# Attribute tiles ahead of both loops, and the edges' bias moved into the third stage, in a graph network on one core

## The chip, the cores and the metric

The kernel runs on one core of one Trainium2 chip. The metric is the time of one execution on the device, in microseconds (us). The time before is the median of three runs; the profile is of one further execution.

## The reference

2,500 nodes of 256 values, 40,000 edges sorted by their target node `dst`, with 128 and 64 attributes for each edge. Two graph-attention layers (four heads, then one head, each with a self loop for every node) are followed by an edge network, whose messages are summed by node and normalised.

```python
def gat_conv(x, src, dst, W, a_s, a_d, b, heads, ch):
    h = (x @ W).reshape(-1, heads, ch)
    al_s = jnp.einsum('nhc,hc->nh', h, a_s)
    al_d = jnp.einsum('nhc,hc->nh', h, a_d)
    e = jax.nn.leaky_relu(al_s[src] + al_d[dst], NEG_SLOPE)
    m = jax.ops.segment_max(e, dst, num_segments=N)
    ex = jnp.exp(e - m[dst])
    denom = jax.ops.segment_sum(ex, dst, num_segments=N)
    alpha = ex / denom[dst]
    out = jax.ops.segment_sum(alpha[:, :, None] * h[src], dst, num_segments=N)
    return out.reshape(-1, heads * ch) + b
...
node_proj = node_h @ W_node + b_node
m1 = node_proj[src] * (dist @ W_dist + b_dist)
m2 = edge_h @ W_edge + b_edge
m = jnp.tanh(jnp.concatenate([m1, m2], axis=1) @ W_comb)
h = jax.ops.segment_sum(m, dst, num_segments=N_NODES)
h = h / jnp.linalg.norm(h, axis=1, keepdims=True)
...
h = jnp.maximum(_layernorm(x, axis=-1), 0.0)
x = x + _L0_gnn_ref(h, edge_index, ...)      # gat_conv, relu, gat_conv
h = jnp.maximum(_layernorm(x, axis=-1), 0.0)
x = x + _L1_gnn_ref(h, edge_attr_128, edge_attr_64, src, dst, ...)
```

## The kernel before

**Tiles.** Nodes lie in 20 tiles of 128 (`NT`), edges in 313 tiles of 128 (`ET`), taken as 157 pairs (`PAIRS`). A loop over edges has 176 steps (`STEPS`, 157 + 19: a pair is visited again where a node tile begins in it), eight to an iteration (`TURN`, 22 iterations). Of these iterations the first 19 (`ROLLED`) are a hardware loop, and the others are written out.

**Stages.** `attention_layer` runs once for each layer. `project_nodes` multiplies the node tiles by the weights, and writes a table of rows to DRAM. `prepare_edges` stands beside the first projection: it builds the lists of steps and the one-hot columns of the edges (`hot`), and its `find_starts` finds each node's first edge. `edge_weights` makes the softmax weights of all edges (`step_ex`). `sum_messages` is the loop over edges. After both layers a third projection writes the table for `edge_network`, in a block of its own.

**A step of `sum_messages`.** POOL gathers two tiles of rows for each pair (L258) into a ring of 40 pairs. Gather t from 80 on waits until step t/2 - 20 is summed; 40 gathers of the first layer and 46 of the second (`NOW_A`, `NOW_B`) are issued in `edge_weights` already, six of the first layer's even ahead of the spreads (L1691). VectorE makes the one-hot of the edges' targets (L1606; L1618 in the second layer, with the weights in it), multiplies the message rows by their weights in the first layer (L1613), and adds a step's sums to the node tile (L1596). TensorE multiplies one-hots by rows (L1573, four records a step). Into these steps, which have TensorE to share, the edges' own part of the third stage is worked: step v turns attribute tile v with two transposes (L1542), ScalarE copies it (L1501), TensorE multiplies it with a bias product of 256 columns (L1550), the edge product (L1551) and the distance product (L1552), ScalarE copies the result (L1509), and SP stores it to `parts_dram` (L1466). SP loads the attributes by groups of four tiles (`Attributes.load`), and the last, short tile by itself (`load_last`). The first layer works 160 tiles, the second 153.

**Ahead of the loops.** At the end of `edge_weights` TensorE transposes the weights of the edges (L1252 in the first layer), ScalarE takes the exponent for the self loops (L1201), and VectorE multiplies all nodes' rows by it in bulk (L1382), copies the transposed weights (L1386) and releases both loops (`ex_used`). In the second layer the maxima are first picked for the nodes by 20 products in four PSUM banks (`pick_nodes`). The last iteration of the second loop also adds `b2` to the 20 tiles of x.

**`edge_network`.** For each pair: POOL gathers two tiles (L1792), SP loads the parts (L1772), VectorE multiplies them (gate, L1889), TensorE turns the product (L1838), ScalarE copies it (L1802), TensorE combines it (L1845), VectorE adds the edges' part (L1895), ScalarE takes tanh (L1808), VectorE places a one-hot (L1902), TensorE scatters (L1856) and VectorE adds (L1910). Behind the last step stand Square (L1827), reduce (L1934), Sqrt (L1829), the reciprocal, 20 updates of x (L1941) and the output (L1780, L1783).

The order on each engine is that of the code; engines meet through semaphores.

## Time and profile before

| what | value |
|---|---|
| time, median of 3 runs | 1549.22 us (1547.3 to 1549.3) |
| the profiled execution's own time | 1550.8 us |
| its span, mean granted clock | 1549.1 us, 0.925 |
| TensorE / weight loads / VectorE / POOL / ScalarE busy | 79% / 62% / 62% / 65% / 32% |
| first projection; its edge weights; its loop | 0 to 61; 61 to 195; 196 to 568 us |
| second projection; its edge weights; its loop | 570 to 599; 599 to 681; 681 to 1059 us |
| third projection; its loop; the end | 1060 to 1093; 1105 to 1529; 1529 to 1549 us |
| mean of one: copy turned L1501, copy parts L1509 | 0.379, 0.491 us |
| mean of one: one-hot L1606, product L1613, add L1596 (first loop) | 0.415, 0.718, 0.423 us |
| from a gather's issue to its landing, median, first and second layer | 3.6, 3.9 us |

The span reaches from the first to the last instruction that the profiler saw; the time of the execution is a little longer. Busy shares are means over stages with different bounds. Times of single instructions come from the profiled execution; the start in a row of a timeline is counted from the span's start, and a row with a count (x4) stands for so many instructions on end.

### The profile page before, as it was taken

Reading aid. Unit: us, or ns where it says so; the run is one execution under the profiler, and the core shown is the slowest. Engines: PE = TensorE matmul, PEld = TensorE weight load, DVE = VectorE, ACT = ScalarE, POOL = GpSimd, SP = SyncE. Lnnn points to the kernel's source line nnn. Section 1 sums busy time; section 2 is a strip of 40 time slices with the busy share of each in tenths; the row PEclk is TensorE's granted clock in tenths of the full one; section 3 lists DMA queues with packets and bytes.
Section 4 is the critical chain, followed back from the end, with each engine's and each line's share of the span. In section 5 each row is a group of like instructions: output and inputs, shape, how many; then the busy total and the mean of one; then the engine's idle time right before and its main releaser. Section 6 shows DMA issues by size and latency. Waiting matters only on the chain. (4 is left out here: it accounts for less than half of the span.)

```text
span 1549.1 us, 31175 instructions
## 1 busy us (share of the span) xinstructions
PE 1228.0 (79%) x7734; PEld 955.2 (62%) x7735; DVE 954.3 (62%) x2286; ACT 502.9 (32%) x1111; POOL 1012.8 (65%) x1049
## 2 busy tenths in 40 slices
PE   2592199998888986759899998985688888888884
PEld 2492077776666775647777777763466666666663
DVE  8899466665555654574444444458466666666667
ACT  1790033333333322013333333312333333333331
POOL 5277776777777617775777777720577777777740
PEclk9796589999999997679999999997899999999997
DMA  7624378887777814467888788830677677777632
GB/s 203 200 69 142 85 206 239 248 254 232 222 221 221 232 58 101 107 197 212 239 239 237 231 242 237 240 99 7 193 205 205 204 205 205 206 207 202 205 118 67
DMA packets 242854, 288.20 MB, mean 186 GB/s; under 512 B 77322, under 2 KB 216183, under 8 KB 242047
## 3 DMA queue, kind: packets, MB, share of 16 engines
q1 hardware_dynamic: 186873, 176.99, 37.3%
q0 software_dynamic: 43008, 105.58, 25.7%
q10 hardware_dynamic: 12906, 4.81, 1.4%
q8 instruction: 33, 0.54, 0.2%
q14 instruction: 34, 0.28, 0.1%
HBM read 212.98 MB, written 74.63 MB: 186 GB/s over the span
## 5 line engine op out<-in xcount | busy, mean ns | idle before, releaser
L1573 PE MATMUL bank<-ring,work 128*128 x1408 | 386.7, 400 | 44.1 <-issue 28.4
L1792 POOL DMA_INDIRECT ring<-node_dram,tile_src x314 | 299.5, 954 | 170.6 <-issue 164.2
L258 POOL DMA_INDIRECT ring<-atable_dram,tile_src x314 | 311.5, 992 | 125.0 <-issue 89.3
L258 POOL DMA_INDIRECT ring<-btable_dram,tile_src x314 | 304.2, 969 | 108.7 <-issue 85.4
L1573 PEld LDWEIGHTS bank<-ring,work 128*128 128x128 f32 x1408 | 244.0, 192 | 108.8 <-issue 83.5
L1509 ACT ACTIVATE work<-bank 128x384 f32<-128x384 f32 x313 | 153.8, 491 | 435.7 <-PE bank L1552 430.5
L1596 DVE TENSOR_TENSOR nodes<-bank,nodes 128x260 f32 (+1 forms) x352 | 149.5, 425 | 230.7 <-PE bank L1573 228.2
L1856 PE MATMUL bank<-ring,work 128*128 x704 | 193.5, 401 | 41.6 <-ACT ring L1808 41.6
L1856 PEld LDWEIGHTS bank<-ring,work 128*128 128x128 f32 x704 | 120.6, 189 | 114.6 <-issue 104.6
L1551 PE MATMUL bank<-w_edge_comb,work 128*128 128x256 f32 x626 | 188.6, 382 | 0.0
L1895 DVE TENSOR_TENSOR work<-bank,ring 128x512 f32<-128x512 f32 x157 | 108.6, 692 | 123.6 <-PE bank L1845 109.5
L1845 PE MATMUL bank<-w_comb,work 128*128 128x256 f32 x628 | 164.4, 385 | 0.0
L1613 DVE TENSOR_TENSOR ring<-ring,step_ex (+1 forms) x157 | 112.7, 718 | 70.9 <-POOLq L252 70.8
L1802 ACT ACTIVATE work<-bank 128x256 f32<-128x256 f32 x157 | 60.3, 384 | 272.8 <-PE bank L1838 263.2
L1501 ACT ACTIVATE work<-bank 128x256 f32<-128x256 f32 x313 | 118.5, 379 | 43.0 <-PE bank L1542 42.5
L1552 PEld LDWEIGHTS bank<-w_dist_ext,work 65*128 65x128 f32 x626 | 119.6, 191 | 17.9
L1552 PE MATMUL bank<-w_dist_ext,work 65*128 65x128 f32 x626 | 121.3, 275 | 0.0
L1618 DVE TENSOR_SCALAR work<-iota_n,step_dst,step_ex 128x128 f32<-128x128 f32 x352 | 106.8, 354 | 23.3 <-issue 19.3
L1845 PEld LDWEIGHTS bank<-w_comb,work 128*128 128x128 f32 x628 | 108.2, 192 | 9.0
L1551 PEld LDWEIGHTS bank<-w_edge_comb,work 128*128 128x128 f32 x626 | 96.3, 194 | 21.4 <-issue 1.3
L1808 ACT ACTIVATE ring<-work 128x512 f32<-128x512 f32 x157 | 97.5, 621 | 2.3 <-DVE work L1895 2.3
L1224 PE MATMUL bank<-work,hot 125*128 125x100 bf16 (+1 forms) x1920 | 72.6, 197 | 28.8 <-DVE work L1307 26.3
(253 smaller groups left out, 1490.3 us busy)
## 6 DMA issues: line engine op xcount, KB each, us to landing
ring<-parts_dram SPq DMA_DIRECT2D x157, 384.0 KB, 3.6
parts_dram<-work SPq DMA_DIRECT2D x156, 384.0 KB
x_nodes<-in_edge_attr_dram SPq DMA_DIRECT2D x40, 256.0 KB
hot<-in_edge_attr_dram SPq DMA_DIRECT2D x38, 256.0 KB
x_nodes<-in_edge_attr_dram SPq DMA_DIRECT2D x40, 128.0 KB
ring<-atable_dram,tile_src POOLq DMA_INDIRECT x314, 3.6
ring<-btable_dram,tile_src POOLq DMA_INDIRECT x314, 3.9
ring<-node_dram,tile_src POOLq DMA_INDIRECT x314
```

The source lines that it names most:

```text
L258: pool.indirect_dma_start(self.ring[:, t % (2 * RING), :], None, table_dram, bass.IndirectOffsetOnAxis(ap=k.tile_src[:, t:t + 1], axis=0)) ...
L1501: act.activation(attrs_t[:, j % 2, :, 0:TE], ps_t[j % 2][:, :, 0:TE], ACT.Copy).then_inc(turned_out, 1)
L1509: act.activation(parts[:, slot, j % PAIR, :], ps_p[j % 2], ACT.Copy).then_inc(parts_ready, 1)
L1551: pe.matmul(ps_p[j % 2][:, 0:D], ea_t, k.w_edge_comb[:, :], start=False, stop=True)
L1552: pe.matmul(ps_p[j % 2][:, D:D + HID], ed_t, k.w_dist[:, :], start=True, stop=True).then_inc(parts_made, 1)
L1573: last = pe.matmul(ps[b], onehot[:, s % MSGS, n, :], pair[:, n * cols:(n + 1) * cols], start=n == 0, stop=n == 1)
L1596: dve.tensor_tensor(to, ps[b], to, ALU.add).then_inc(added, 1)
L1613: dve.tensor_tensor(pair, pair, bcast(weights, [[1, 2 * H], [0, D // H + 1]]), ALU.mult).then_inc(msg_ready, 1)
L1792: pool.indirect_dma_start(node[:, q % HELD, n, :], None, table_dram, bass.IndirectOffsetOnAxis(ap=k.tile_src[:, t:t + 1], axis=0)).then_in ...
L1845: last = pe.matmul(ps_z[s % 2][:, n * D:(n + 1) * D], gated_t[:, s % 2, n, :], k.w_comb1[:, :], start=True, stop=True)
L1856: last = pe.matmul(ps_s[b], onehot[:, s % MSGS, n, :], pair[:, n * D:(n + 1) * D], start=n == 0, stop=n == 1)
L1895: dve.tensor_tensor(z[:, s % 2, :].rearrange("p (n c) -> p n c", n=2), ps_z[s % 2].rearrange("p (n c) -> p n c", n=2), parts[0:TE, s % HEL ...
```

## The change

- `Attributes` takes over the attribute work, and begins it ahead of the loops: 16 tiles in the first layer (`AHEAD_A = 2` iterations), worked behind the ex transposes, and 8 in the second (`AHEAD_B = 1`), worked between the node picks, which have two PSUM banks now instead of four. ScalarE copies them ahead of the self loops' exponent. Step v of a loop then works tile v + 16 or v + 8, and the last steps none.
- The bias product leaves `products`. The third stage's `combine` puts one bias product of 512 columns under each pair of products instead.
- The bulk multiply by the self weights becomes one multiply for each node tile, two or three in each of the loop's first eight steps; the copies of the transposed weights stand ahead of it. The adds of `b2` go one to an iteration, and the load of x for them goes behind SP's first iteration.
- The search for the nodes' first edges is written with a difference, a clamp and one reduce, and goes into the first projection; some of the compares go behind it. SP stores the zeros ahead of the loads of `hot`. The six early gathers go, the spreads wait only for the starts and the zeros, and 44 gathers in place of 40 are issued in `edge_weights` of the first layer.
- The third projection is in the block of `edge_network`, with the first eight loads of parts ahead of it. POOL makes the one-hots of the 19 steps after the last pair. Square, reduce, Sqrt, reciprocal and update go by four groups of five node tiles, among the last steps.
- 17 iterations are rolled instead of 19.

```diff
-ROLLED = 19
+ROLLED = 17
+
+AHEAD_A, AHEAD_B = 2, 1
...
-FIRST_GATHERS = 6
-NOW_A, NOW_B = 40, 46
+NOW_A, NOW_B = 44, 46
...
+    NODE_PICKS = 2
...
+        def load_ahead():
+            sp.wait_ge(rows_read, groups)
+            for g in range(2):
+                attributes.load(k, sp, g, g)
+
+        if not by_tile:
+            load_ahead()
         sp.wait_ge(ex_ready, 1)
...
             sp.dma_start(ex_v, ex_rows.rearrange("(p c) h q -> p c h q", c=KEYS)).then_inc(ex_in, 16)
 
-        sp.wait_ge(rows_read, groups)
-        for g in range(2):
-            attributes.load(k, sp, g, g)
+            load_ahead()
...
             store_halves(act, n)
+        attributes.copy_ahead(act)
         act.wait_ge(self_ready, 1)
         act.activation(self_x, self_e, ACT.Exp).then_inc(self_done, 1)
...
+                if i % 2 and NT - i < 2 * TURN * attributes.ahead:
+                    attributes.work_ahead(k, pe, TURN * attributes.ahead - (NT - i) // 2 - 1)
...
+            for u in range(TURN * attributes.ahead):
+                attributes.work_ahead(k, pe, u)
...
-        for h in range(H):
-            loop = table[:, :, h * (D // H + 1):(h + 1) * (D // H + 1)]
-            dve.tensor_tensor(loop, loop, bcast(self_x[:, :, h], [[H, NT], [0, D // H + 1]]), ALU.mult)
...
+    def self_loop(dve, i):
+        loop = table[:, i, :].rearrange("p (h c) -> p h c", h=H)
+        dve.tensor_tensor(loop, loop, bcast(self_x[:, i, :], [[1, H], [0, D // H + 1]]), ALU.mult)
...
+    def products(self, k, pe, u, j):
+        pe.wait_ge(self.turned_out, u + 1)
+        at_least(pe, self.parts_ready, u - 1)
+        ea_t, ed_t = self.turned_sb[:, j % 2, 0, :], self.turned_sb[0:DC + 1, j % 2, 1, :]
+        pe.matmul(self.ps_p[j % 2][:, 0:D], ea_t, k.w_edge_comb[:, :], start=True, stop=True)
+        pe.matmul(self.ps_p[j % 2][:, D:D + HID], ed_t, k.w_dist[:, :], start=True, stop=True
+                  ).then_inc(self.parts_made, 1)
+
+    def work_ahead(self, k, pe, u):
+        if u == 0:
+            self.turn(k, pe, 0, 0, 0)
+        if u + 1 < TURN * self.ahead:
+            self.turn(k, pe, u + 1, (u + 1) % TURN, (u + 1) // TURN)
+        self.products(k, pe, u, u % TURN)
...
+    def copy_ahead(self, act):
+        n = TURN * self.ahead
+        self.copy_turned(act, 0, 0)
+        for u in range(n):
+            if u + 1 < n:
+                self.copy_turned(act, u + 1, (u + 1) % TURN)
+            self.copy_parts(act, u, u % TURN, u // TURN)
...
-            pe.matmul(ps_p[j % 2][:, 0:D], k.ones3[:, :], k.bias3[:, :], start=True, stop=False)
-            pe.matmul(ps_p[j % 2][:, 0:D], ea_t, k.w_edge_comb[:, :], start=False, stop=True)
...
-                if still(v, tiles):
-                    turn(v, s, it)
+                u = v + TURN * ahead
+                if still(u, tiles):
+                    attributes.turn(k, pe, u, s, it + ahead)
...
-                if still(v, tiles):
-                    products(v, s)
+                if still(u, tiles):
+                    attributes.products(k, pe, u, s)
...
+                if isinstance(v, int) and v < TURN:
+
+                    for i in range(s * NT // TURN, (s + 1) * NT // TURN):
+                        self_loop(dve, i)
...
-                if first_tile > 0 and isinstance(v, int) and v >= STEPS - TURN:
-                    for i in range(s * NT // TURN, (s + 1) * NT // TURN):
-                        dve.wait_ge(x_in, 16)
-                        dve.tensor_tensor(k.x[:, i, :], k.x[:, i, :], k.b2[:, :], ALU.add)
-
+                if first_tile > 0 and s == TURN - 1 and (not isinstance(it, int) or 0 < it <= NT):
+
+                    dve.wait_ge(x_in, 16)
+                    x_tile = k.x[:, bass.ds(it - 1, 1), :].rearrange("p a c -> p (a c)")
+                    dve.tensor_tensor(x_tile, x_tile, k.b2[:, :], ALU.add)
...
             if inputs:
-                pool.wait_ge(stored, all_stored)
-                pool.wait_ge(k.tile_src_ready, 1)
-                for v in range(FIRST_GATHERS):
-                    rows.gather(k, pool, table_dram, v)
                 pool.wait_ge(k.start_ready, 1)
                 pool.wait_ge(k.zero_out, 64)
...
+        def place_late(pool, v):
+            at_least(pool, summed, v + 1 - MSGS)
+            for n in range(2):
+                last = pool.tensor_scalar(onehot[:, v % MSGS, n, :], k.iota_n[0:TE, :], step_dst[:, v, n:n + 1], None,
+                                          ALU.is_equal)
+            last.then_inc(late_onehot, 1)
...
+            for g in range(FEWS):
+                few = slice(FEW * g, FEW * (g + 1))
+                act.wait_ge(added, final_after(g) + 1)
+                act.activation(square[:, few, :], acc[:, few, :], ACT.Square).then_inc(square_ready, 1)
+                act.wait_ge(squared, g + 1)
+                act.activation(norm[:, few], norm[:, few], ACT.Sqrt).then_inc(rooted, 1)
...
             def combine(v, s):
+                at_least(pe, z_ready, v - 1)
+
+                pe.matmul(ps_z[s % 2], k.ones3[:, :], bcast(k.bias3[:, :], [[0, 2], [1, D]]), start=True, stop=False)
                 pe.wait_ge(turned_out, v + 1)
-                at_least(pe, z_ready, v - 1)
                 for n in range(2):
                     last = pe.matmul(ps_z[s % 2][:, n * D:(n + 1) * D], gated_t[:, s % 2, n, :], k.w_comb1[:, :],
-                                     start=True, stop=True)
+                                     start=False, stop=n == 1)
                 last.then_inc(combined, 1)
```

## Rows read from the trace of the kernel before

**Rows 1.** Waits in the first loop, 240 to 538: us, times, longest.

```profile
DVE ring L1613 <- POOLq L252: 70.8, 70, 1.7
...
PEld bank L1550 <- ACT work L1501: 10.9, 58, 0.2
```

**Rows 2.** Timeline of POOL, first layer: start, us, instruction, [idle before <- releaser].

```profile
73.75 0.96 POOL L258 DMA_INDIRECT ring<-atable_dram,tile_src  x1 [25.78 <-DMA atable_dram<-nodes]
...
239.48 0.95 POOL L258 DMA_INDIRECT ring<-atable_dram,tile_src  x1 [4.08 <-PE bank L1573]
...
537.12 0.95 POOL L258 DMA_INDIRECT ring<-atable_dram,tile_src  x1 [0.30 <-issue]
```

**Rows 3.** Timeline of TensorE, one step of the first loop.

```profile
300.94 0.27 PE L1550 MATMUL bank<-bias,ones 65*128 65x256 bf16 x1
...
301.05 0.59 PE L1551 MATMUL bank<-w_edge_comb,work 128*128 128x256 f32 x2
```

**Rows 4.** Timeline of TensorE and VectorE, end of the first loop.

```profile
553.07 14.40 PE L1573 MATMUL bank<-ring,work 128*128 x64
...
567.75 0.43 DVE L1596 TENSOR_TENSOR nodes<-bank,nodes 128x260 f32 x1 [0.21 <-DVE nodes L1596]
```

**Rows 5.** Windows, L1573, second loop: TensorE, weight loads, clock, DMA, GB/s.

```profile
728.00:1008.00 280.00, 139.57 (x507) 86.78 (x508) 0.99 0.83 238
```

**Rows 6.** Timeline of POOL, gather 80 and the last one of the second layer.

```profile
727.83 0.95 POOL L258 DMA_INDIRECT ring<-btable_dram,tile_src  x1 [13.33 <-PE bank L1573]
...
1020.71 0.95 POOL L258 DMA_INDIRECT ring<-btable_dram,tile_src  x1 [0.30 <-issue]
```

**Rows 7.** Timeline of TensorE and VectorE, end of the second loop.

```profile
1024.18 0.69 PE L1542 MATMUL bank<-ident,hot 128*128 128x128 f32 x2 [5.12 <-DMA hot<-in_edge_attr_dram]
...
1036.98 8.40 PE L1573 MATMUL bank<-ring,work 128*128 x32 [0.78 <-DVE nodes L1596]
...
1058.72 0.43 DVE L1596 TENSOR_TENSOR nodes<-bank,nodes 128x257 f32 x1 [0.49 <-PE bank L1573]
```

**Rows 8.** Timeline of TensorE in the third stage, two scatters running.

```profile
1304.35 1.13 PE L1856 MATMUL bank<-ring,work 128*128 x4 [0.23 <-ACT ring L1808]
...
1306.79 1.13 PE L1856 MATMUL bank<-ring,work 128*128 x4 [0.23 <-ACT ring L1808]
```

**Rows 9.** Timeline of the kernel's end: VectorE, ScalarE and the output.

```profile
1528.43 0.42 DVE L1910 TENSOR_TENSOR nodes<-bank,nodes 128x256 f32 x1 [0.43 <-PE bank L1856]
...
1528.89 4.75 ACT L1827 ACTIVATE ring<-nodes 128x1280 f32<-128x1280 f32 x4 [18.72 <-DVE nodes L1910]
...
1530.26 5.67 DVE L1934 TENSOR_REDUCE work<-ring 128x5 f32<-128x1280 f32 x4 [1.40 <-ACT ring L1827]
...
1533.66 1.28 ACT L1829 ACT_TABLE_LOAD   x1
...
1536.72 8.01 DVE L1941 SCALAR_TENSOR_TENSOR x_nodes<-nodes,work,x_nodes 128x256 f32<-128x256 f32 x20
...
1544.78 0.45 SPq L1783 DMA_DIRECT2D out_dram<-x_nodes  x1
```

**Rows 10.** Timeline of TensorE, start of the first loop.

```profile
169.40 2.37 PE L1252 MATMUL bank<-ident,work 80*128 80x80 f32 x16 [6.84 <-DMA work<-aw_ex_rows]
...
197.08 2.09 PE L1573 MATMUL bank<-ring,work 128*128 x4 [0.49 <-DVE ring L1613]
```

**Rows 11.** Timeline of VectorE and TensorE, start of the second loop.

```profile
674.09 5.57 DVE L1382 TENSOR_TENSOR nodes<-nodes,work 128x5140 f32<-128x5140 f32 x1 [0.29 <-ACT work L1201]
...
683.08 2.07 PE L1573 MATMUL bank<-ring,work 128*128 x4 [0.71 <-DVE work L1618]
```

**Rows 12.** Timeline of VectorE, first gate of the third stage.

```profile
1105.02 0.43 DVE L1889 TENSOR_TENSOR work<-ring 128x256 f32<-128x256 f32 x1 [6.38 <-DMA ring<-node_dram,tile_src]
```

**Rows 13.** Timeline of POOL, two of its first instructions.

```profile
1.42 2.25 POOL L367 IOTA ring<- 128x2560 int32 x1
...
5.97 0.29 POOL L378 TENSOR_SCALAR_AFFINE_SELECT ident<-ident 128x128 f32<-128x128 f32 x1
```

More of the change, by code:

```diff
@@ L104 @@
 EARLY_SHARES = 5
+EARLY_HALVES = 7
 NEG = -1.0e38
 SKIP = 1 << 20
+FRACTION = 4 * TE
 ROW_MUL, ROW_SHIFT = 205, 10
@@ L308, in prepare_edges @@
     start = room.take(P, [NT])
+    whole_i = room.take(P, [NT], I32)
     tab_f = room.take(1, [2, STEPS + SUM_LAG])
@@ new lines, in edge_weights, with __init__ @@
+    return self_loop
+class Attributes:
+    def __init__(self, k, name, first_tile, ahead):
+        self.first_tile, self.ahead = first_tile, ahead
+        bytes_of_x = (NT - 1) * D - ATTRS
+        if first_tile == 0:
+            room = k.x[0:TE, 0:NT - 1, :].rearrange("p i c -> p (i c)")[:, bytes_of_x:]
+            products = Room(k.work[:, :])
+        else:
+            room = k.hot[0:TE, 0:4 * ATTRS].bitcast(FP32)
+            products = Room(k.hot[:, 4 * ATTRS:8 * ATTRS].bitcast(FP32))
+        self.sb = room.rearrange("p (g n t c) -> p g n t c", g=2, n=2, t=GROUP)
+        self.turned_sb = products.take(DE, [2, 2, P])
+        self.parts = products.take(P, [2, PAIR, D + HID])
+        self.used = products.at
+        self.ps_t = [k.bank[4 + i][:, 0:2 * P].rearrange("p (n c) -> p n c", c=P) for i in range(2)]
+        self.ps_p = [k.bank[6 + i][:, 0:D + HID] for i in range(2)]
@@ new lines, in turn @@
+    def turn(self, k, pe, u, j, it):
+        if isinstance(u, int) and u == 0:
+            pe.wait_ge(self.preset, 2)
+        pe.wait_ge(self.ready[j // GROUP], 32 * it + 32)
+        at_least(pe, self.turned_out, u - 1)
+        for n in range(2):
+            last = pe.transpose(self.ps_t[j % 2][:, n, 0:TE], self.sb[:, j // GROUP, n, j % GROUP, :],
+                                k.ident[0:TE, 0:TE])
+        last.then_inc(self.turned, 1)
+    def products(self, k, pe, u, j):
[5 more added lines that the diff above has]
+                  ).then_inc(self.parts_made, 1)
@@ L1437, in sum_messages @@
     ps = [k.bank[i][:, 0:cols] for i in range(SUMS)]
-    attrs = attributes.sb
-    attrs_t = room.take(DE, [2, 2, P])
-    parts = room.take(P, [2, PAIR, D + HID])
-    ps_t = [k.bank[4 + i][:, 0:2 * P].rearrange("p (n c) -> p n c", c=P) for i in range(2)]
-    ps_p = [k.bank[6 + i][:, 0:D + HID] for i in range(2)]
+    parts, parts_ready, parts_out, turned = (attributes.parts, attributes.parts_ready, attributes.parts_out,
+                                             attributes.turned)
     onehot_ready = sem("onehot_ready")
```

285 lines of the change are left out of this document (155 added, 130 removed).

## The prediction

> **What bounds the kernel now.** I read the view of cores first (one core, granted clock 0.925, so nothing is throttled for long), then the stages by the first and last instruction of each loop, and in each loop the waits. There are three loops, one after another, and each has another bound, so the busy shares of the table say little.
>
> In the first layer's loop VectorE's message product waits for POOL's report of landed rows in 70 steps [rows 1]: POOL sets the pace. Its timeline says how: gather 80 starts when step 20 has been summed, and from there 234 gathers follow at 1.27 us each [rows 2]. What the loop can win is thus at its two ends: how early step 20 is summed, and how much is left after the last gather. TensorE's own step of 1.87 us lies under the 2.5 us of two gathers. After the last gather come eight steps at 1.87 us with attribute work, 16 steps of sums alone at 0.90 us (64 records, 14.40 us), and the last add ends at 568.2, 31.1 us after that gather's start [rows 2, 4].
>
> In the second layer's loop TensorE is the bound: 507 records of the sums are 127 steps in 280 us, 2.21 us each, loop overhead included [rows 5]. POOL runs on without waits from gather 80 to the last [rows 6], and the end comes 38 us after that one. There the reader is to see a stop of 5.12 us for the last attribute tile, sums at 1.05 us (32 records in 8.40 us), and the last add at 1059.15, which is 331.3 us after gather 80 [rows 6, 7].
>
> In the third stage a pair takes 2.44 us from scatter to scatter, and before each TensorE idles 0.23 us for the tanh [rows 8]. From the last add, which ends at 1528.85, to the end of the span are 20.3 us with Square, reduce, Sqrt and 20 updates in a row [rows 9].
>
> **Attribute tiles ahead, first layer.** The ex transposes end at 169.40 + 2.37 = 171.8 [rows 10]; the 16 tiles then need two copies each on ScalarE (0.38 + 0.49 us by the means in the table, with hand-over 0.95), 15.2 us. About 3 us go to a slow clock at first (the first four sums took 2.09 us [rows 10], warm ones 0.90 [rows 4]), 2 us to stores: 192. The self weights are queued behind those copies on ScalarE, and VectorE's first product behind them, so the first sum comes at about 194.4, not 197.1. The self products (5.57 us as one instruction in the second layer [rows 11]; I take as much here) are spread over eight steps: these are VectorE-bound, 2.2 us each (one-hot 0.42, product 0.72 and add 0.43 by the table, plus 0.7); twelve at 1.87 less 0.11 and two loop turns follow, 40 us against the 42.4 between [rows 10] and gather 80 [rows 2]. Step 20: 234.5, 5 us earlier. POOL must follow: its own queue runs without a gap from 73.75 to 235.4, and waited only 4.08 us for step 20. But now its 20 spreads go ahead of the wait of 25.78 us for the table [rows 2], so it has the room. Bounds: 0 (copies take 5 us longer) to 11 (no slow clock, no store wait).
>
> At the end no step after 144 carries attribute work. Last gather, landing 3.6 us (the table's), product 0.7, then 20 steps at 0.90 and an add: 24 in place of 31.1, gain 7 (bounds 4 and 8). First layer: 12.
>
> **Second layer.** Removing the bias product saves what it keeps from the next, 301.05 - 300.94 = 0.11 us [rows 3]: steps of 2.10. From step 20 to 145: 125 x 2.10 = 262.5; the stop for the last tile stays, 5.1, with 4.4 us of slow steps behind it (12.8 us from the tile's turn to 1036.98, less 8.4 [rows 7]); then 31 steps at 1.05, 32.6. The b2 adds, which hold the last eight steps at 1.87 now, go one to an iteration, under TensorE's bound. Sum 304.6 against 331.3: gain 26.7. The gathers allow it: the last starts some 293 us after gather 80 [rows 6] and lands 3.9 later. At the start the self product (5.57 us) goes out from ahead of the first sum [rows 11], but TensorE works 8 tiles between the node picks, and those have two banks, not four. I take 2 us earlier at the first sum and 2 over the 20 steps: 4 (0 to 9). Second layer: 31, bounds 18 (the steps stay at 2.21) to 36.
>
> **Third stage.** The first gate waits 6.38 us for its gather [rows 12], with eight loads of parts on the same DMA engines. Those are now in flight during the projection: 4.5 (0 to 6). The bias, 512 columns a pair, is 2 x 0.11 = 0.22 us on TensorE, ahead of the wait for the turned gate. I cost it at nothing, since TensorE idles 0.23 us for the tanh in each step [rows 8]; without that cover it costs 157 x 0.22 = 34.5.
>
> The 19 one-hots after the last pair go to POOL, two compares of 128 columns each. No row shows such a compare on POOL: the nearest are a select of 128x128 at 0.29 us and an iota of 128x2560 at 2.25 [rows 13]. I take the select, near in shape: 0.6 us a step, under the 0.90 of four sums in the first loop's tail [rows 4].
>
> At the end only the last group follows the last add: Square 1.2 (a quarter of 4.75), reduce 1.4, Sqrt and reciprocal with hand-over 1.0, five updates 2.0 (0.40 each), then the output as now, 4.3 from the issue [rows 9], and one more hand-over, some 11 us in place of 20.3: gain 9. Less 2 because three groups' reduces and updates (10 us of VectorE) now lie in the last 19 steps: 7 (2 to 9).
>
> The timeline shows one table load, 1.28 us at 1533.66, and the first Square after the tanh ran without one [rows 9]; so alternating costs nothing here once Sqrt's table is in. The Trainium skill ("ScalarE: Activation LUTs", section "Table sets: the hidden batching unit") says to batch activations by set, which speaks against a Square and a Sqrt per group. By that rule the last group would have two exposed loads, an estimate of 2.6 us by this row's duration, 1499 in the end; the trace agrees only that a load costs 1.28.
>
> **The rest.** The rewritten search for starts and its move into the projection, the zero stores ahead of the hot loads, two rolled turns fewer: at nothing, since the copies of 16 tiles and POOL's spreads end later than what they feed; if they are not hidden, 3 us either way.
>
> **Sum.** 12 + 31 + 4.5 + 7 = 54.5. The profiled execution took 1550.8 us, 1.6 (0.1%) above the median of the runs: 1550.8 - 54.5 = 1496.
>
> **The rivals.** *The forecast*, 1481 to 1515: chance 0.60.
>
> *The bias is exposed in the third stage.* For it: the idle of 0.23 us is hardly longer than 0.22, and in turns of the loop TensorE may be the later one. Against it: the bias stands before a wait that TensorE has anyway. Fully exposed: 1496 + 34.5 = 1531; chance 0.14.
>
> *The change doesn't shorten the loops as meant.* For it: in the first loop the bias product waited for ScalarE's copy 58 times [rows 1], so the edge product may wait there instead; reports lag the gathers, so that the tail may not shrink. Then 13.8 of the second layer (125 x 0.11) and 7 of the first are lost: 1496 + 21 = 1517; with the loops' starts unmoved too (9), 1526. Against it: that wait was 0.2 us at most, 10.9 in sum. Chance 0.16.
>
> *POOL's one-hots make it slower.* POOL does them in order, four ahead at most, and TensorE's scatter waits for each. At x us a compare a step takes 2(x + 0.3) in place of 0.9 [rows 4], over 19 steps: at x = 1.6 the loss is 55 and the gain is gone; at the iota's 2.25 us it is 80, and the time 1496 + 80 = 1576. Against it: the select's row. Chance 0.05. The rest, 0.05, are delays at both loops' starts, near 1510 to 1550.
>
> **How the numbers follow.** I give the likeliest, 1496. The range takes in the bounds of the terms, whose gains add up to 24 at the least and 70 at the most, 1481 to 1527, and reaches to the exposed bias: 1481 to 1530; what lies outside is POOL's case and the tails, under 0.2. A change counts from 0.2%, 3 us: faster has the forecast, both middle rivals and half the rest, 0.92; same 0.03; slower 0.05.
>
> **What would show it.** Right: gather 80 of the first layer near 234.5 and the last add 24 us after the last gather; no bias product in either loop and 2.10 us a step in the second; a last add there about 305 us after gather 80; the third stage still at 2.44 us a pair with TensorE's wait for the tanh gone; POOL compares near 0.3 us; 11 to 12 us from the last add to the end. Wrong: a period of 2.66 there, an edge product that waits for ScalarE, scatters that wait for POOL, or a first sum of either layer later than now.

## The result: 23 us faster, where 54 were forecast

| | before | after |
|---|---|---|
| time, median | 1549.26 us (4 runs, 1547.3 to 1549.93) | 1526.04 us (4 runs, 1524.5 to 1527.65) |
| ratio, 95% interval | | 0.9852 [0.9835, 0.9869] |
| profiled execution, its span | 1550.8, 1549.1 us | 1526.28, 1524.3 us |

The direction and the range held (1481 to 1530), the size did not: 24.5 us by the profiled executions against 54.5. The 1526 lies outside the forecast proper (1481 to 1515), in the part of the range that was kept for the bounds and the rivals. The two traces, cut at the same events:

| stretch (profiled executions, us) | before | after | forecast | measured |
|---|---|---|---|---|
| start of the span to the first sum, first layer | 197.08 | 204.37 | -2.7 | **+7.3** |
| first sum to gather 80 | 42.4 | 40.8 | -2.3 | -1.6 |
| gather 80 to the last gather | 297.6 | 303.9 | 0 | **+6.3** |
| last gather to the end of the last add | 31.1 | 24.8 | -7 | -6.3 |
| that add to the second layer's first sum | 114.9 | 114.7 | -2 | **-0.2** |
| first sum to gather 80 | 44.8 | 44.0 | -2 | -0.8 |
| gather 80 to the end of the last add | 331.3 | 308.3 | -26.7 | -23.0 |
| that add to the third stage's first gate | 45.9 | 42.0 | -4.5 | -3.9 |
| first gate to the end of the last add | 423.8 | 429.8 | +2 | **+6.0** |
| last add to the end of the span | 20.3 | 11.6 | -9 | -8.7 |

Six terms came as forecast within 4 us; the four in bold hold 22.1 of the 30 that are missing (7.3 + 2.7, 6.3, 2 - 0.2, 6.0 - 2). Each column is one trace, and one trace scatters: in seven further runs whose start is that of the changed kernel, the first sum comes at 202.1 to 207.0 us, so the +7.3 could as well be 5 or 10.

**The first layer's start.** TensorE, ScalarE, VectorE and the DMA issues of SP's queue (SPq) after the ex transposes, answering to [rows 10]:

```profile
171.41 2.37 PE L1272 MATMUL bank<-ident,work 80*128 80x80 f32 x16 [7.00 <-DMA work<-aw_ex_rows]
...
178.59 2.89 SPq L1561 DMA_DIRECT2D parts_dram<-work  x2
...
181.52 0.47 SPq L1456 DMA_DIRECT2D x_nodes<-in_edge_attr_dram  x1
...
184.67 0.49 ACT L1505 ACTIVATE work<-bank 128x384 f32<-128x384 f32 x1 [1.55 <-DMA parts_dram<-work]
186.56 0.69 PE L1474 MATMUL bank<-ident,x_nodes 128*128 128x128 f32 x2 [3.34 <-DMA x_nodes<-in_edge_attr_dram]
194.20 0.44 PE L1474 MATMUL bank<-ident,x_nodes 128*128 128x128 f32 x2 [2.39 <-DMA x_nodes<-in_edge_attr_dram]
199.98 0.27 ACT L1219 ACTIVATE work<-work 128x80 f32<-128x80 f32 x1
202.36 0.81 DVE L1418 TENSOR_TENSOR nodes<-nodes,work 128x260 f32<-128x260 f32 x2 [19.58 <-issue]
202.53 0.44 PE L1474 MATMUL bank<-ident,x_nodes 128*128 128x128 f32 x2 [3.68 <-DMA x_nodes<-in_edge_attr_dram]
204.37 2.10 PE L1634 MATMUL bank<-ring,work 128*128 x4 [1.41 <-DVE ring L1672]
```

The reader sees two loads of attributes that come late. SP issues the next group's load behind the two stores of the finished group, and each store waits for copies that ScalarE makes. TensorE then waits for the load (3.34, 2.39 and 3.68 us), ScalarE for stores. Last comes the self loops' exponent, L1219, 0.27 us of work queued behind all the copies; VectorE's first self product follows it.

**The first layer's gathers and its end.** POOL, answering to [rows 2], and VectorE's product beside two gathers; then VectorE's last add, answering to [rows 4]:

```profile
245.21 0.94 POOL L262 DMA_INDIRECT ring<-atable_dram,tile_src  x1 [16.40 <-PE bank L1634]
...
510.11 0.70 DVE L1672 TENSOR_TENSOR ring<-ring,step_ex 128x520 f32<-128x520 f32 x1 [0.56 <-POOLq L256]
510.34 1.29 POOL L262 DMA_INDIRECT ring<-atable_dram,tile_src  x1 [0.30 <-issue]
511.93 0.95 POOL L262 DMA_INDIRECT ring<-atable_dram,tile_src  x1 [0.30 <-issue]
512.95 0.70 DVE L1672 TENSOR_TENSOR ring<-ring,step_ex 128x520 f32<-128x520 f32 x1 [1.47 <-POOLq L256]
513.18 1.29 POOL L262 DMA_INDIRECT ring<-atable_dram,tile_src  x1 [0.30 <-issue]
...
549.11 0.94 POOL L262 DMA_INDIRECT ring<-atable_dram,tile_src  x1 [0.30 <-issue]
...
573.43 0.43 DVE L1651 TENSOR_TENSOR nodes<-bank,nodes 128x260 f32 x1 [0.44 <-PE bank L1634]
```

A gather that begins 0.23 us into a product takes 1.29 us, its neighbour 0.95. After gather 80, 27 gathers last over 1.05 us and give 10.4 us of extra time; before there were 11 with 3.5. That is 6.9 of extra time, where the stretch grew by 6.3. The idle time between the gathers is the same in both, 71.0 us.

**The second layer and the step into the third stage.** POOL, VectorE and TensorE, answering to [rows 6, 7, 11, 12]:

```profile
672.97 1.09 DVE L1311 SCALAR_TENSOR_TENSOR x_nodes<-x_nodes,work,bank 128x320 f32<-128x320 f32 x2 [0.44 <-PE bank L1263]
...
732.60 0.95 POOL L262 DMA_INDIRECT ring<-btable_dram,tile_src  x1 [13.71 <-PE bank L1634]
...
1000.15 0.69 PE L1474 MATMUL bank<-ident,hot 128*128 128x128 f32 x2 [4.53 <-DMA hot<-in_edge_attr_dram]
...
1031.84 8.51 PE L1634 MATMUL bank<-ring,work 128*128 x32 [0.80 <-DVE nodes L1651]
...
1040.50 0.43 DVE L1651 TENSOR_TENSOR nodes<-bank,nodes 128x257 f32 x1 [0.61 <-PE bank L1634]
...
1082.94 0.42 DVE L1986 TENSOR_TENSOR work<-ring 128x256 f32<-128x256 f32 x1
```

VectorE now waits for TensorE between the node picks, 0.44 us here and up to 1.54. The 20 picks take 22.7 us (661.09 to 683.75) in place of 17.4, which eats the bulk product's 5.57 us [rows 11].

**The third stage.** TensorE, two scatters running, with the bias product ahead of the first, answering to [rows 8]; then POOL's one-hots, ScalarE and VectorE in the last steps, and the output, answering to [rows 9]:

```profile
1481.37 0.38 PE L1936 MATMUL bank<-bias,ones 65*128 65x512 bf16 x1
1482.63 1.13 PE L1953 MATMUL bank<-ring,work 128*128 x4
...
1485.06 1.13 PE L1953 MATMUL bank<-ring,work 128*128 x4
...
1490.04 18.64 POOL L1870 TENSOR_SCALAR work<-iota_n,step_dst 128x128 f32<-128x128 f32 x32 [0.63 <-PE bank L1953]
...
1495.29 1.28 ACT L1921 ACT_TABLE_LOAD   x1
1495.61 1.48 DVE L2030 TENSOR_REDUCE work<-ring 128x5 f32<-128x1280 f32 x1
...
1499.07 2.73 DVE L2041 SCALAR_TENSOR_TENSOR x_nodes<-nodes,work,x_nodes 128x256 f32<-128x256 f32 x5
1501.72 0.41 DVE L2007 TENSOR_TENSOR nodes<-bank,nodes 128x256 f32 x1
1502.34 0.42 DVE L2007 TENSOR_TENSOR nodes<-bank,nodes 128x256 f32 x1 [0.21 <-DVE nodes L2007]
...
1512.31 0.42 DVE L2007 TENSOR_TENSOR nodes<-bank,nodes 128x256 f32 x1 [0.21 <-DVE nodes L2007]
...
1520.20 0.45 SPq L1864 DMA_DIRECT2D out_dram<-x_nodes  x1
```

Two scatters lie 2.43 us apart, as before, and the wait for the tanh that stood ahead of each is gone. POOL's compare takes 0.58 us (18.64 / 32). The last 19 adds end 22.2 us after that of pair 156; before it was 16.8. From the first reduce on, VectorE runs nearly without a pause there: reduce, adds that wait 0.21 for the add before, and updates at 0.55 us each (2.73 / 5).

These 5.4 are one part of the +6.0; the adds between the two ends win 1.6. The other part is at the front. The first add ends 13.1 us after the first gate in place of 10.9. The windows behind that gate, TensorE alone (its busy time, its granted clock, DMA), say why:

```profile
1083.00:1087.00 4.00, 3.14 (x9) 0.50 0.23 60
1087.00:1091.00 4.00, 3.62 (x10) 0.50 0.46 101
1091.00:1095.00 4.00, 4.00 (x14) 0.60 0.70 199
1095.00:1099.00 4.00, 3.99 (x21) 1.00 0.55 155
```

The granted clock stands at the low level, 1.2 GHz, for some 11 us behind the gate. In the kernel before, the first gate is at 1105.02, and the second and third windows of the same length behind it show 0.71 and 1.00:

```profile
1109.00:1113.00 4.00, 3.16 (x10) 0.71 0.51 136
1113.00:1117.00 4.00, 3.73 (x19) 1.00 0.70 171
```

TensorE had idled 8.59 us ahead of its first turn, 12.92 before, so the shorter idle did not buy an earlier rise. No run was made on this.

### The profile page after: what moved, and what is told of

Same layout as the page of the kernel before. It is cut to its first block and busy times, and to the rows that moved or that the text cites. A ratio compares the mean times of both kernels' runs of the same rounds, so it can differ in the third digit from the quotient of the medians.

```text
span 1524.3 us, 30684 instructions
## 1 busy us (share of the span) xinstructions
PE 1251.6 (82%) x7578; PEld 978.0 (64%) x7579; DVE 946.8 (62%) x2304; ACT 504.8 (33%) x1114; POOL 1041.1 (68%) x1087
## 5 line engine op out<-in xcount | busy, mean ns | idle before, releaser
L262 POOL DMA_INDIRECT ring<-atable_dram,tile_src x314 | 318.5, 1014 | 111.8 <-issue 91.4
L262 POOL DMA_INDIRECT ring<-btable_dram,tile_src x314 | 301.0, 958 | 109.3 <-issue 88.4
L1505 ACT ACTIVATE work<-bank 128x384 f32<-128x384 f32 x160 | 78.5, 491 | 219.2 <-PE bank L1483 214.4
L1893 ACT ACTIVATE work<-bank 128x256 f32<-128x256 f32 x157 | 60.3, 384 | 268.7 <-PE bank L1930 268.7
L1505 ACT ACTIVATE hot<-bank 128x384 f32<-128x384 f32 x153 | 75.2, 491 | 191.8 <-PE bank L1483 186.4
L1939 PEld LDWEIGHTS bank<-w_comb,work 128*128 128x128 f32 x628 | 120.8, 192 | 15.7
L1482 PE MATMUL bank<-w_edge_comb,work 128*128 128x256 f32 x320 | 101.2, 399 | 0.0
L1482 PE MATMUL bank<-w_edge_comb,hot 128*128 128x256 f32 x306 | 93.6, 387 | 1.4 <-ACT hot L1497 1.4
L1242 PE MATMUL bank<-work,hot 125*128 125x100 bf16 (+1 forms) x1920 | 71.7, 195 | 22.2 <-DVE work L1339 18.9
L1242 PEld LDWEIGHTS bank<-work,hot 125*128 125x128 fp8e4 x1920 | 70.9, 100 | 23.8 <-DVE work L1339 11.3
L1665 DVE TENSOR_TENSOR work<-iota_n,step_dst 128x256 f32<-128x256 f32 x176 | 73.1, 416 | 14.3 <-issue 10.7
```

What stands on the lines that cost most here:

```text
L262: pool.indirect_dma_start(self.ring[:, t % (2 * RING), :], None, table_dram, bass.IndirectOffsetOnAxis(ap=k.tile_src[:, t:t + 1], axis=0)) ...
L1242: last = pe.matmul(pick[g % PICKS][:, j, :, :], columns, parts[:, n, :, :], start=n == 0, stop=n == 2)
L1482: pe.matmul(self.ps_p[j % 2][:, 0:D], ea_t, k.w_edge_comb[:, :], start=True, stop=True)
L1505: act.activation(self.parts[:, slot, j % PAIR, :], self.ps_p[j % 2], ACT.Copy).then_inc(self.parts_ready, 1)
L1939: last = pe.matmul(ps_z[s % 2][:, n * D:(n + 1) * D], gated_t[:, s % 2, n, :], k.w_comb1[:, :], start=False, stop=n == 1)
```

## The experiments

Ratios are to the kernel before, on the same chip. Medians of the kernel before, taken beside each group of runs, lie between 1546.3 and 1549.8 us, so small differences are read from the stretches of the trace.

**The first layer's start.** Theory 1: loads queued behind stores, and the exponent behind 16 tiles' copies, make the first sum late. Its rival: the eight tiles more that are worked ahead are paid back at the loop's end, so that taking them back gains nothing.

*a_ahead8*, eight tiles ahead, as in the second layer:

```diff
-AHEAD_A, AHEAD_B = 2, 1
+AHEAD_A, AHEAD_B = 1, 1
```

> Eight tiles ahead of the first loop instead of 16 (AHEAD_A = 1); the other eight go back into its last steps. Theory 1 (the start of the first loop is late because the attribute loads of tiles 8 to 15 stand on SP behind stores, and the self loops' exponent on ScalarE behind all 16 tiles' copies): the eight copies end at 185, the exponent follows at once, the first sum comes at about 189.5 us (204.4 in the changed kernel), gather 80 starts near 230 (245.2), and the tail behind the last gather grows by 2 (from 24.8 to 27): about 13 less, 1513. Rival (what 16 tiles ahead cost at the start they give back at the end): the tail is back at 31, and the time stays within 3 of 1526.

Measured: 1509.34 us, ratio 0.9743 [0.9724, 0.9762]. ScalarE, TensorE and POOL there:

```profile
185.01 0.27 ACT L1219 ACTIVATE work<-work 128x80 f32<-128x80 f32 x1
188.61 2.10 PE L1634 MATMUL bank<-ring,work 128*128 x4 [1.11 <-DVE ring L1672]
...
232.16 0.95 POOL L262 DMA_INDIRECT ring<-atable_dram,tile_src  x1 [0.30 <-issue]
```

The exponent runs 15 us earlier, the first sum comes 15.8 us earlier, gather 80 13.0 us. POOL had waited 16.40 us for step 20; now no gather of this layer waits as long as 0.4 us, so POOL bounds the whole loop. The tail is 23.8 us, not longer than with 16 tiles: the rival falls.

*a_sls* lets SP issue the load between the two stores:

```diff
-                for h in range(2):
-                    store(2 * n + h, h)
+                store(2 * n, 0)
                 if not isinstance(n, int) or n + 2 < 2 * iters:
                     load(n + 2, g)
+                store(2 * n + 1, 1)
```

> SP's order in both loops is store, load, store instead of store, store, load. Theory 1: the load of tiles 8 to 11 is issued at 179.5 instead of 181.5, that of tiles 12 to 15 at about 184 instead of 189.5, TensorE's waits of 3.3 and 2.4 us for them shrink to 1 to 2 in sum, the first sum comes at about 198 and not 204.4: 6 less, 1520. Rival (the copies on ScalarE and the stores that free their slots set the pace of the 16 tiles, whatever the loads do): the first sum moves by less than 2, 1525.

Measured: 1522.0 us, 0.9825 [0.9801, 0.9849]; first sum at 199.9 (-4.5), gather 80 at 240.6.

*a_exp* puts the exponent behind the first eight tiles' copies:

```diff
+            if between and u == TURN:
+                between()
...
-        attributes.copy_ahead(act)
-        act.wait_ge(self_ready, 1)
-        act.activation(self_x, self_e, ACT.Exp).then_inc(self_done, 1)
+        attributes.copy_ahead(act, self_exp if by_tile else None)
+        if not by_tile:
+            self_exp()
```

> In the first layer the self loops' exponent stands on ScalarE behind eight tiles' copies and not behind 16. Theory 1: the exponent ends at about 186, VectorE makes the first self products and one-hots at 188 and not 202.4, the first sum comes right behind the last product of tile 15, at about 199.5 and not 204.4, and the eight steps with self products are shorter as VectorE is ahead: gather 80 is 6 earlier, 1520. Rival (TensorE's attribute tiles set the first sum, the exponent is on time anyway): within 2 of 1526.

Measured: 1521.09 us, 0.9827 [0.9808, 0.9846]; first sum at 201.2 (-3.2), gather 80 at 239.2. Each half of the theory moves gather 80 some 5 us earlier by itself, with all 16 tiles still worked ahead. Their intervals overlap that of the change, so the starts are the evidence, one trace each: in the seven runs with an unchanged start the first sum comes at 202.1 to 207.0 us and gather 80 at 242.4 to 247.3, and both runs lie 0.9 to 3.1 us below. The direction is shown, the size only roughly. In a_exp VectorE's first self product starts at 188.98 already, and the first sum still comes only at 201.2, behind TensorE's sixteen tiles: the exponent's place in the queue is not the larger part of the delay.

**The third stage.** *c_norm_end* makes all squares, reduces, roots and updates behind the last add again, still by groups:

```diff
-                        if isinstance(v, int) and v == final_after(g) + 4:
-                            reduce(g)
-                        if isinstance(v, int) and v == final_after(g) + 7:
-                            finish(g)
+                        pass
...
-                act.wait_ge(added, final_after(g) + 1)
+                act.wait_ge(added, STEPS)
```

> All of Square, reduce, Sqrt and update go behind the last add again, still by four groups. Theory (VectorE is the bound of the last 19 steps, since three groups' reduces and updates fill it): the adds after the last pair take 17 to 18 us and not 24, and the end 20 and not 11.6: 2.5 more, 1528.5. Rival (the prediction's sizes: the groups slow the adds by 2 only): 6.7 more, 1533.

Measured: 1529.4 us, 0.9872 [0.9856, 0.9889]. The time is about what was expected, but the last steps don't run at TensorE's pace. POOL's one-hots and two adds running:

```profile
1491.42 18.54 POOL L1870 TENSOR_SCALAR work<-iota_n,step_dst 128x128 f32<-128x128 f32 x32 [0.63 <-PE bank L1955]
...
1504.50 0.42 DVE L2009 TENSOR_TENSOR nodes<-bank,nodes 128x256 f32 x1 [0.73 <-PE bank L1955]
1505.66 0.42 DVE L2009 TENSOR_TENSOR nodes<-bank,nodes 128x256 f32 x1 [0.73 <-PE bank L1955]
```

The adds are 1.16 us apart: two compares of POOL at 0.58. So POOL is the second bound there, just under VectorE: the last 19 adds take 20.0 us against 22.2 with the groups among them and 16.8 before. The spread normalisation costs about 2.2 on top of POOL's 3.2, and saves 8.6 behind the last add (the output's last issue ends 16.5 us after it here, 7.9 in the changed kernel).

*c_late_dve* gives the 19 one-hots back to VectorE:

```diff
-                    if still(v, PAIRS):
-                        place(v, s)
+                    place(v, s)
...
-            for v in range(PAIRS, STEPS):
-                place_late(pool, v)
```

> The changed kernel with the 19 one-hots behind the last pair on VectorE again. Theory (VectorE is full in the last 19 steps: 19 adds of 0.42 and three groups of some 4.1 us are 20.3 of its 24): 19 x 0.41 = 7.8 more, 6 to 8 in all, 1533. Rival (TensorE's 0.87 a step is the bound there): within 2 of 1526.

Measured: 1524.32 us, 0.9843 [0.982, 0.9865]; the last 19 adds take 23.4 us, 1.2 more. The expected loss did not come. The rival has the time right, but not its reason: a step takes 23.4 / 19 = 1.23 us, not TensorE's 0.87. VectorE's timeline there:

```profile
1503.19 0.41 DVE L2002 TENSOR_TENSOR nodes<-bank,nodes 128x256 f32 x1
1503.52 0.41 DVE L1994 TENSOR_TENSOR work<-iota_n,step_dst 128x256 f32<-128x256 f32 x1
...
1504.65 2.07 DVE L2035 SCALAR_TENSOR_TENSOR x_nodes<-nodes,work,x_nodes 128x256 f32<-128x256 f32 x5
```

A one-hot fills the 0.21 us in which an add waits for the add before, and the five updates take 2.07 us, not 2.73: without POOL's compares beside them they run at 0.41 each. Moving the one-hots away hardly relieved VectorE.

**The bias.** *bias_back* puts it under the edge product in both loops again and takes it from the third stage:

```diff
+        pe.matmul(self.ps_p[j % 2][:, 0:D], k.ones3[:, :], k.bias3[:, :], start=True, stop=False)
+        pe.matmul(self.ps_p[j % 2][:, 0:D], ea_t, k.w_edge_comb[:, :], start=False, stop=True)
...
-                pe.matmul(ps_z[s % 2], k.ones3[:, :], bcast(k.bias3[:, :], [[0, 2], [1, D]]), start=True, stop=False)
```

> The bias product of 256 columns is back in both loops, and the one of 512 columns is out of the third stage; all else as in the changed kernel. Theory (the bias is hidden in the third stage and took 0.11 us off each step of the second loop): the third stage keeps its 2.57 us a pair, the second loop's 125 steps take 13.8 more, the first loop nothing between gather 80 and the last: 12 to 14 more, 1539. Rival (the bias costs in the third stage, part of 0.22 us a pair): the third stage is faster without it, by 5 to 34, and the time is 1535 at most, down to 1505.

Measured: 1529.39 us, 0.9879 [0.9844, 0.9915]. Without the bias TensorE idles before each scatter again, and nothing is won. Two scatters there:

```profile
1299.98 1.13 PE L1952 MATMUL bank<-ring,work 128*128 x4 [0.23 <-ACT ring L1900]
...
1303.20 1.13 PE L1952 MATMUL bank<-ring,work 128*128 x4 [0.23 <-ACT ring L1900]
```

(An iteration's end lies between these two.) From the add of pair 16 to that of pair 144 a pair takes 2.561 us without the bias and 2.559 with it (327.8 and 327.6 us over 128): hidden. In the second layer the loop is 6.5 us longer (314.8, a step of 2.19 in place of 2.14), not 13.8; as kernels that left this loop alone took 307.4 to 310.5, the bias is worth 4 to 7 there.

In the first layer nothing was expected to change between gather 80 and the last gather, but that stretch takes 301.0 us, 2.9 less than in the changed kernel (303.1 to 304.1 in the runs that leave its steps alone). Up to 350 us, 10 gathers are long (over 1.05 us), as before, where the changed kernel has 17; at the written-out steps near 510 to 535 us both have 10. So taking the bias out of the steps also lengthened gathers.

*b_b2_last* puts the `b2` adds into the last eight steps:

```diff
-                if first_tile > 0 and s == TURN - 1 and (not isinstance(it, int) or 0 < it <= NT):
+                if first_tile > 0 and isinstance(v, int) and v >= STEPS - TURN:
```

> The adds of b2 stand in the last iteration of the second loop again, two or three to a step. Theory (they held the last eight steps at 1.87 us): the last eight steps take 0.8 us more each, 6 to 7 in sum, and the steps before win less than 1 from the adds that leave them: 1532. Rival (VectorE has room there): within 2 of 1526.

Measured: 1527.13 us, 0.9882 [0.9844, 0.992]. The second loop takes 311.2 us, 2.8 more, where kernels that left it alone took 307.4 to 310.5, so neither the time nor the whole loop decides. The last eight steps do. TensorE, the first two and the last of them:

```profile
1026.90 2.27 PE L1634 MATMUL bank<-ring,work 128*128 x8 [0.80 <-issue]
...
1038.13 1.13 PE L1634 MATMUL bank<-ring,work 128*128 x4 [0.38 <-issue]
```

From the first of these records to the end of the last they take 12.4 us, as before the change (12.4), against 8.51 for the 32 records at 1031.84 in the changed kernel: 3.9 more, by the theory's mechanism, but not its 6 to 7.

**The gathers' pace.** Theory 2: a gather that starts inside a VectorE operation with two inputs in SBUF waits for its end (2b), and the written-out steps start the product ahead of the gather where rolled ones start it beside it (2a). Rivals: any large VectorE operation does it, or the transfers on the queues do.

*a_one_input* multiplies by 0.5 in place of the weights, which leaves the weights out and one input:

```diff
-                        dve.tensor_tensor(pair, pair, bcast(weights, [[1, 2 * H], [0, D // H + 1]]),
-                                          ALU.mult).then_inc(msg_ready, 1)
+                        dve.tensor_scalar(pair, pair, 0.5, None, ALU.mult).then_inc(msg_ready, 1)
```

> The message product of the first loop reads one input and multiplies by a constant; the edges' weights are left out of the messages. Theory 2 (a gather is stretched from 0.95 to 1.3 or 1.4 us when VectorE's product with two inputs in SBUF has begun just before it, which is why 234 gathers take 303.9 us in the changed kernel and 297.6 before): no gather of the first loop is over 1.1 us, and the 234 take 293 to 295. Rival (the gathers are stretched by traffic of the DMA engines): as many long ones as now, 27, and 303.

Measured: 1526.92 us (2 runs), 0.9871 [0.9832, 0.9911]; the gathers take 310.3 us, more than with the weights. VectorE and POOL there:

```profile
402.92 0.43 DVE L1672 TENSOR_SCALAR ring<-ring  x1 [1.59 <-POOLq L256]
403.03 1.14 POOL L262 DMA_INDIRECT ring<-atable_dram,tile_src  x1 [0.30 <-issue]
404.48 0.94 POOL L262 DMA_INDIRECT ring<-atable_dram,tile_src  x1 [0.30 <-issue]
```

A one-input product stretches a gather too, so "two inputs only" falls. The transfers are the same, and the extra time follows the product's end (0.32 us of it left at the gather's start, 0.19 added): the rival of the queues falls as well.

*a_one_port* takes the same product with a stride, at 0.70 us:

```diff
+                        apart = pair.rearrange("p (n x) c -> p x c n", n=2)
+                        dve.tensor_scalar(apart, apart, 0.5, None, ALU.mult).then_inc(msg_ready, 1)
```

> As the one-input product (weights left out), but it takes its columns with a stride, so that it can't run at the short product's double rate (0.43 us) and takes about 0.7. Theory 2b (a gather is held up by a product that uses VectorE's second read port, either for a second input or for the double rate, until that product ends): no gather of the first loop is over 1.05 us, and the 234 take 293 to 295 us. Rival (any VectorE instruction on SBUF that starts just ahead of a gather stretches it): one gather in each pair stays at 1.14 or longer, 305 and more.

Measured: 1538.24 us (2 runs), 0.9932 [0.9906, 0.9958]; gathers 318.8 us, 93 of the 234 stretched, most of them to 1.25. 2b, as it was put, falls.

*a_rolled18* keeps one more iteration rolled:

```diff
-ROLLED = 17
+ROLLED = 18
```

> 18 iterations are rolled and not 17. Theory 2a (ten of the long gathers, at 510 to 535 us, come from steps 136 to 147, which are written out now: there the product starts some 0.2 us ahead of each second gather, in rolled steps it starts with it): six to eight of them go, the 234 gathers take 2 to 3 less, 1523.5. Rival (they come from the place in the loop, not from the rolling): as many long gathers, the time within 1 of 1526.

Measured: 1520.86 us, 0.9833 [0.9802, 0.9864]; gathers 301.2 us, long ones 19 in place of 27, and eight of those between 510 and 535 us are gone. 2a holds by the trace; the ratio alone would not show it.

With bias_back this gives the count of the long gathers, up to 350 us and behind: before the change 10 and 1, with the bias back 10 and 10, with 18 iterations rolled 17 and 2, in the changed kernel 17 and 10. Each run undoes one of the two additions, 2.9 and 2.7 of the 6.3 us.

**The second layer's start.** *b_picks_first* works the eight tiles behind all picks; theory: the picks wait for the attribute work between them, rival: for their two banks.

```diff
-                if i % 2 and NT - i < 2 * TURN * attributes.ahead:
-                    attributes.work_ahead(k, pe, TURN * attributes.ahead - (NT - i) // 2 - 1)
...
+            for u in range(TURN * attributes.ahead):
+                attributes.work_ahead(k, pe, u)
```

> In the second layer TensorE works its eight tiles ahead behind the node picks and the transposes of the weights, not between the picks. Theory (the picks take 22.7 us in place of 17.4 because attribute work stands between them, not because they have two banks): they end 5 earlier, at 678.5, the tiles then take 8 to 9 us, and the first sum comes at about 688 as before: within 2 of 1526. Rival (two banks make them slow): the picks stay at 22 us and the first sum comes 6 later, 1532.

Measured: 1535.57 us, 0.9909 [0.9887, 0.9932]. The picks still take 22.7 us, and the tiles come on top: the first sum stands 119.9 us behind the first layer's end, 114.7 in the changed kernel, and gather 80 another 4.4 later. The theory falls: with two banks, moving the tiles gains nothing. What the rival foretold came; combo2 tests it.

**A better version.** *combo1* joins eight tiles ahead, 18 rolled iterations and the third group's updates ahead of the last reduce; *combo2* gives the picks four banks, with two waits that keep the picks and the transposes before and behind them out of each other's banks; *combo3* adds the load between the stores.

```diff
-    NODE_PICKS = 2
+    NODE_PICKS = 4
...
+        ps_node = [k.bank[i][:, 0:EC] for i in (0, 2, 3, 1)]
...
+            finish(FEWS - 2)
+            reduce(FEWS - 1)
+            finish(FEWS - 1)
```

> Eight tiles ahead of the first loop, 18 rolled iterations, and the third group's update ahead of the last group's reduce behind the last add. If these are worth what they were worth apart (16.7 and 5, of which the runs' own spread may be 2, and 1 for the order at the end): 1505. If 16 tiles ahead and 18 rolled act on the same gathers: 1509.

> As combo1, with four banks for the node picks of the second layer (0, 2, 3, 1, as 4 to 7 hold attribute tiles now). If two banks made the picks slow: they take 17.5 to 19 us and not 22.7, the first sum of the second layer comes 4 to 5 us earlier behind the first layer's end, 1503. If the attribute work between them does: within 2 of combo1, 1507.

> As combo2, with SP's order store, load, store. With eight tiles ahead no load is waited for at the start of the first loop; in the loops the loads come a store earlier, which only the load of the last tile or none would show: within 2 of combo2.

Measured: 1507.4 us, 0.9727 [0.9704, 0.9751]; 1505.42, 0.9733 [0.9707, 0.9758]; 1504.82, 0.9727 [0.9703, 0.9751]. By the ratios these three are one, and not clear of a_ahead8 alone (0.9743 [0.9724, 0.9762]); combo1 lies between its two expected times. By the trace the four banks bring the picks to 19.5 us, not to the 17.4 of before, and the second layer's first sum to 109.6 us behind the first layer's end (112.3 in combo1). combo3 is the fastest by its median: 2.7% under the kernel before, and 0.9727 / 0.9852 = 0.987 of the changed one.

## Why the prediction was off

**"... 2 us to stores: 192."** This step failed, and cost 10. The 15.2 us of copies were summed as if TensorE and ScalarE had the attributes at hand; the code, as a_sls' edit shows it, has SP issue load n + 2 behind store 2n + 1, and the store waits for the copies. Stops of 2.4 to 3.7 us for loads and 1.2 to 1.6 for stores took the exponent to 200, 8 us late, and the first sum to 204.4. The other 2 lie behind the exponent: VectorE's first product starts 2.1 us after the exponent's end, and the trace names nothing that it waits for. The prediction named the exponent's place in the queue and did not ask what it costs to leave it there: a_exp moves it and the first sum comes 3.2 earlier, a_sls moves the load for 4.5 (both within some 2 us), and a_ahead8 gets 15.8 by working eight tiles less. Its upper bound for the copies, 5 us longer, was too small.

**The gathers' pace, "234 gathers follow at 1.27 us each", was carried over unchanged.** It costs 6.3. The pace was an average over stretched and unstretched gathers [rows 2], and which ones stretch depends on where VectorE's product starts. Two additions are shown by runs: the written-out steps (a_rolled18: 2.7 back), and the bias product's leaving the steps, which the prediction counted as a gain in the second layer alone (bias_back: 2.9 back). Why steps without it start the product ahead of more gathers is not shown.

**"... but TensorE works 8 tiles between the node picks, and those have two banks, not four. I take 2 us earlier".** The mechanism was named, its price not worked out: 5.3 us, as much as the bulk product gave. The banks are 3.2 of it (combo2: 22.7 to 19.5). Moving the tiles alone gave nothing back (b_picks_first); the last 2.1 stay open.

**"Less 2 because three groups' reduces and updates now lie in the last 19 steps".** They cost 5.4, in two layers: POOL's two compares of 0.58 us make a step 1.16 in place of 0.90 (c_norm_end: 3.2), and VectorE's work among them the rest. The two overlap: without the compares on POOL the adds still take 23.4 (c_late_dve). The POOL rival thus had the right mechanism and far too high a price, 1.6 us and above; the select's row gave 0.29, half of what was measured. The end itself is right: 11.6 against "some 11".

**The first gate's gain (4.5) was right at its row, 3.9, but 2.2 of it went back** in a longer stretch at the low clock, which the prediction did not look at.

**The second layer's 26.7 was 23.0, from other shares.** A step takes 2.14 us (steps 24 to 136), not 2.10, which over 125 steps is some 4.5, more than the whole miss. The bias product gives 4 to 7 there (bias_back), not 13.8: some 0.05 us a step, where [rows 3] gave 0.11. Matmuls overlap, and the start-to-start gap of two lines in one step of another loop was not this loop's gain. The `b2` adds give 3.9 (b_b2_last), and the rest, 12 to 15 by difference, is left to the tiles ahead; no run parts it further.

**Right.** The bias is hidden in the third stage, as costed at nothing: the rival of 34.5 us falls by bias_back. The first layer's tail is 24.8 against 24, and the rival "reports lag the gathers" falls; but the 24 was not what its own terms add up to (3.6 + 0.7 + 18 + 0.4 = 22.7), so a part of this agreement is luck. One table load stands at the end: four times Square and Sqrt by turns needed no other, so that nothing was paid for alternating. The Trainium skill's rule of batching by table set ("ScalarE: Activation LUTs", section "Table sets: the hidden batching unit"), weighed in the prediction at 2.6 us, had nothing to bear on with this pair.

The rival "the change doesn't shorten the loops as meant" gave 1517 and 1526, and 1526 was measured; but that is mostly chance. Its clause that the loops' starts don't move came about and worse (the first gather 80 is 5.7 later, the second layer's 1.0 earlier behind the first layer's end); the rest did not happen: the loops' ends did shorten (6.3 and 23.0), and by the profile's page the edge product (L1482) idles for ScalarE's copy 0.0 us in the first layer and 1.4 in the second.

## What to carry to other kernels

Work that is moved ahead of a loop has queues of its own: follow its loads behind the stores that free their buffers, and look for a short instruction on the critical path that now stands behind it. Here half as many tiles ahead gave the same end of the loop and a start 16 us earlier. A stretch whose pace is "unchanged" must still be asked what shifts in it: where a POOL-bound loop meets VectorE, an offset of 0.2 us between the two decided whether a gather took 0.95 or 1.29 us.

## What the runs showed of the hardware

- A gather of 0.95 us that starts inside VectorE's product ends later by about what is left of the product at that moment, less 0.13 us (510.81 - 510.34 - 0.13 = 0.34; measured 1.29 - 0.95 = 0.34), up to 0.52. If both start together (within 0.02 us, as in most rolled steps) nothing is added. The `b2` add, with two inputs in SBUF, does the same (0.36 us left, 1.17). Gathers that began inside the second layer's one-hot, one SBUF tile with scalars, up to 0.30 us before its end, or inside an add with one input in PSUM, up to 0.39 us before its end, still took 0.95. For the strided one-input product the figure is 0.28 and not 0.13 (0.59 left, 1.26).
- The Trainium skill ("SBUF — State Buffer", section "🔬 SBUF: two separate sides") says that VectorE and GpSimd share a port pair as a lock: whichever starts first holds it for the whole instruction, when VectorE's runs in a two-port mode or, against a GpSimd operation that reads SBUF, has two SBUF inputs. The product, the `b2` add and the adds from PSUM agree with it, if the gather counts as one that reads SBUF (its row numbers, `tile_src`, lie there). The one-input products of 0.43 and 0.70 us, which also stretch gathers, fit only if they run in a two-port mode, and the second layer's one-hot, which does not, then doesn't fit unless it runs in another; no run here tells the mode.
- POOL's compare of 128x128 takes 0.58 us, twice the select of the same shape [rows 13], and VectorE's updates took 0.55 us beside it, 0.41 without it.
